# A six-layer transformer on one core: the next layer's first sequence prepared inside the last five feed-forward groups

## The chip, the cores and the metric

One core of a Trainium2 chip. The metric is the device time of one execution in microseconds (us), lower is better; the kernel before was run three times, and one further execution was profiled.

## What is computed

Four blocks, each with residual and layer norm, on 16 sequences of 256 tokens by 128 channels: a causal attention, an expert network, a lookback attention and, with three quarters of the time, a network of six layers. Only this last one is touched:

```python
for i in range(DEPTH):          # 6
    x = attn_layer(shift_tokens(x), Wqkv[i], q_scale[i], k_scale[i], Wo[i]) + x
    x = ffn_layer(shift_tokens(x), ln_g[i], ln_b[i], W1[i], b1[i], W2[i], b2[i]) + x

def attn_layer(x, Wqkv, qs, ksc, Wo):   # 16 heads of 64, windows of 32
    q, k, v = split(x @ Wqkv)           # 3 x 1024 columns
    q, k = l2norm(q) * qs, l2norm(k) * ksc
    q = q * cos * scale + rotate_half(q) * sin * scale      # k with 1/scale
    k = k * cos / scale + rotate_half(k) * sin / scale
    return local_attention(q, k, v) @ Wo    # each window sees itself and the one before

def ffn_layer(x, g, bln, W1, b1, W2, b2):
    xn = (x - mean) / sqrt(var + 1e-5) * g + bln
    a, gate = split(xn @ W1 + b1)           # 2 x 341
    return a * gelu(gate) @ W2 + b2
```

`shift_tokens` takes the second half of the channels from the token before. All data are float32.

## The kernel before

`l1_network` writes one program for each engine by hand; each runs in its own order, and semaphores (`after(engine, semaphore, count)`) hold them together. X, all sequences, stays in SBUF. One hardware loop (`Fori`) of six passes is one layer:

- **prologue** for sequence 0: PE turns x, projects eight chunks of q and k (`project_qk`, chunks 0 to 7, 512 columns each) and four of V, and turns the first four normed chunks (`turn_qk`); ACT copies and squares; DVE multiplies each chunk by the rotary tables (`rotate`) and sums its squares; POOL adds the rotary products (`add`) and multiplies by the inverse norms (`norm`), which ACT makes with ln and exp (`inverse_norms`). DVE makes the layer's rotary `tables` first.
- **attention** for 16 sequences: while sequence N is scored and weighed, N+1 is projected, rotated and normed.
- **feed forward** for eight groups of two sequences, here called **G0 to G7**. In group g, PE runs `hidden` three times (h0, h1, h2: two 128x512 matmuls each), `ff_out` of group g-1 (out: 24 matmuls and one bank of PSUM) and `ff_turn_normed` of group g+1 (turn: four transposes); ACT runs three gelus; POOL makes `rstd` of g+1 by a power and stages half of x of g+2; DVE's order is stats of g+1, gated 0, normalise g+1, gated 1, copy of normed g+1, add_ff of g-1 (two adds), gated 2. The order of one group on PE:

```python
hidden(M, p, 0, not prev)
hidden(M, p, 1, not prev)
if prev:
    ff_out(M - 1, 1 - p, g == 1)
if left:
    ff_turn_normed(M + 1, 1 - p)
hidden(M, p, 2, not prev)
```

SP issues all DMAs in order: a layer's attention weights (`after(sp, s_x, 2 * NB * l)`: all attention adds of the layer before), its feed-forward weights (after all groups of the layer before), for each sequence nine placements of V for the windows, and for each group a **shift** (two DMAs that bring the second half of the channels one token down, into `fxs`; stats wait for it). PSUM's eight banks are `pp` 0 to 3, `pS` and `pW` two each; chunks of q and k use `pp` 0 and 1 in turn, turn of group g `pp` 0 or 1, out `pp` 3.

PE waits at a layer's start for the last group's sum (`f_y`); POOL for two staged sequences of the new layer only for group 0 of the layer before. In the loop every semaphore count is worked out from the loop's register.

Of the kernel before, what the change touches and what calls it, by code (L numbers as in the profile page):

```python
# [20 lines left out]
P = 128  # L21
# [1616 lines left out]
def l1_network(nc, env, weights, consts):  # L1638
# [49 lines left out]
    with ExitStack() as ctx:  # L1688
# [124 lines left out]
        def layers(eng, attention, feed_forward, prologue, layer_start=None, on_pair=None):  # L1813
# [16 lines left out]
        def groups(eng, l, one):  # L1830

            def pair(i, first, last):
                for p in range(2):
                    one(l * NG + 2 * i + p, 2 * i + p, p, not (first and p == 0), 1 - p if last else 2)
            for i in range(NG // 2):
                pair(i, i == 0, i == NG // 2 - 1)

        @block.sync
        def _(sp):
# [6 lines left out]
            with sp.Fori(0, LAYERS) as l:  # L1846
# [3 lines left out]
                after(sp, s_x, 2 * NB * l)  # L1850
                sp.dma_start(wqkv[:, :], of("Wqkv").rearrange("o c n -> c (o n)")).then_inc(s_wa, 16)
                sp.dma_start(wo[:, :, :], of("Wo").rearrange("o (k p) n -> p (o k) n", p=P)).then_inc(s_wa, 16)
                sp.dma_start(qks[:, 0, :], of("q_scale").broadcast_to([P, D])).then_inc(s_wa, 16)
                sp.dma_start(qks[:, 1, :], of("k_scale").broadcast_to([P, D])).then_inc(s_wa, 16)
                after(sp, f_x, NG * l)
                sp.dma_start(w1[:, :], of("W1").rearrange("o c n -> c (o n)")).then_inc(s_wf, 16)
# [13 lines left out]
                sp.wait_ge(s_clear, 3)  # L1870
                with sp.Fori(0, NB // 2) as i:
                    for u in range(2):

                        N = l * NB + 2 * i + u
                        for j in range(NT):
                            after(sp, s_V, 4 * N + 2 * j + 2)
                            for f in range(2):
                                lo, hi = 64 * f, 64 * f + W
                                own = Vn[:, j, :].rearrange("p (c f n) -> p f c n", c=4, f=2)[:, f, :, :]

                                def place_v(to, rows, m, src):
                                    sp.dma_start(to[rows:rows + src.shape[0], u, m, :].rearrange(
                                        "p (c n) -> p c n", c=4), src).then_inc(s_vx[u], 16)

                                place_v(V, lo, 2 * j, own[0:64, :, :])
                                place_v(V, lo, 2 * j + 1, own[64:P, :, :])
                                place_v(Vx, hi, 2 * j, own[0:W, :, :])
                                place_v(Vx, lo, 2 * j + 1, own[W:P - W, :, :])
                                if j == 0:
                                    place_v(Vx, lo, 2, own[P - W:P, :, :])  # L1890
                for g in range(NG):
                    M, p, o = l * NG + g, g % 2, TG * g
                    after(sp, s_x, 2 * NB * l + 2 * GR * (g + 1))
                    held(sp, s_held)
                    after(sp, f_xn, M - 1)
                    held(sp, s_held)
                    sp.dma_start(fxs[1:P, p, :, C // 2:C], X[0:P - 1, o:o + TG, C // 2:C]).then_inc(f_sh[p], 16)
                    sp.dma_start(fxs[0:1, p, 1::NT, C // 2:C], X[P - 1:P, o:o + TG:NT, C // 2:C]).then_inc(f_sh[p], 16)
# [3 lines left out]
        def _(pool):  # L1902
# [41 lines left out]

            def prologue(N, l):
                after(pool, f_x, NG * (l - 1) + 1)
# [737 lines left out]
```

## Time and profile before

| | us |
|---|---|
| median of three runs (lowest, highest) | 4645.14 (4640.55, 4652.28) |
| the profiled execution | 4643.52 |
| its span, first to last instruction | 4641.7 |
| busy: PE, DVE, ACT, POOL | 4093.0, 3365.0, 2392.2, 2163.8 |
| mean granted clock of TensorE, share of 2.4 GHz | 0.961 |

A layer takes about 580 us (the first and the last of six loads of Wqkv start at 1087.9 and 3988.4); there are five ends of a layer with another behind it. The stretches below lie around the end of the first layer. In the rows below a table of stretches gives, for each stretch, its length, busy time and instructions of PE, PE's weight loads, DVE, ACT and POOL, the granted clock, the DMA engines' share and GB/s. A timeline row gives start, length, engine, source line, operation, output <- inputs, count, and in brackets the idle time before it and what ended it ("issue": nothing that the profile shows). Rows by source line give min/median/max ns.

### The profile page before, as it was taken

How to read it: one execution, taken by the hardware profiler on the slowest of the kernel's cores; microseconds unless marked ns; L12 is line 12 of the kernel's file. 1: busy time of each engine (PE TensorE's matmuls, PEld its weight loads, DVE VectorE, ACT ScalarE, POOL GpSimd, SP SyncE). 2: the span in 40 equal slices, each digit the busy share in tenths (PEclk: the TensorE clock that was granted, in tenths of full speed). 3: DMA queues.
4: the chain of work that ended last, by engine and by line, in shares of the span. 5: the costliest groups of instructions: out<-in, count | busy, mean ns of one | idle time of the engine just before them, and what ended most of it. 6: DMA issues, size and time to landing. Idle time of an engine off the chain costs nothing. (4 is left out here: it accounts for less than half of the span.)

```text
span 4641.7 us, 175927 instructions
## 1 busy us (share of the span) xinstructions
PE 4093.0 (88%) x68914; PEld 2806.2 (60%) x68915; DVE 3365.0 (72%) x7216; ACT 2392.2 (52%) x5386; POOL 2163.8 (47%) x2301
## 2 busy tenths in 40 slices
PE   7999749576999889998899989999889998899995
PEld 4566416454666656666566665666656666566663
DVE  4777450576888778887788877888778887788876
ACT  4666423123666546665366653666536665366651
POOL 2444300103566436664366643666436664366651
PEclk9999769798999999999999999999999999999998
DMA  1000003003333223332233322333223332223221
GB/s 41 5 5 3 1 21 98 8 0 85 66 71 66 47 65 70 66 68 49 65 70 64 71 48 65 67 67 69 50 65 66 68 68 51 64 64 71 62 57 43
DMA packets 478517, 249.52 MB, mean 54 GB/s; under 512 B 65782, under 2 KB 472516, under 8 KB 476740
## 3 DMA queue, kind: packets, MB, share of 16 engines
q1 hardware_dynamic: 477764, 238.93, 23.1%
q8 instruction: 539, 8.83, 0.8%
q14 instruction: 214, 1.75, 0.1%
HBM read 35.40 MB, written 4.19 MB: 9 GB/s over the span
## 5 line engine op out<-in xcount | busy, mean ns | idle before, releaser
L1921 POOL TENSOR_TENSOR n_pre<-n_tt 128x512 f32<-128x512 f32 x768 | 970.9, 1275 | 886.1 <-DVE n_tt L2394 886.1
L2394 DVE TENSOR_TENSOR n_tt<-n_pp,n_rot 128x1024 f32<-128x1024 f32 x768 | 922.2, 1220 | 378.6 <-ACT n_sq L2255 378.5
L1942 POOL TENSOR_TENSOR n_pre<-n_pre,n_rn 128x512 f32<-128x512 f32 x768 | 776.6, 1042 | 284.4 <-ACT n_rn L2263 284.4
L2021 PE MATMUL n_pp<-n_wqkv,n_xT 128*128 128x512 f32 x1536 | 787.9, 615 | 10.7 <-ACT n_xT L2250 10.4
L2255 ACT ACTIVATE n_sq<-n_pp 128x512 f32<-128x512 f32 x768 | 459.1, 598 | 595.5 <-PE n_pp L2021 584.7
L2401 DVE TENSOR_REDUCE n_ss<-n_sq 128x8 f32<-128x512 f32 x768 | 518.8, 676 | 0.0
L2275 ACT COPY n_qkT<-n_pp 128x512 f32<-128x512 f32 x768 | 436.6, 594 | 136.6 <-PE n_pp L2037 136.1
L2037 PE MATMUL n_pp<-ident,n_pre 128*128 128x128 f32 x3072 | 433.2, 274 | 19.7 <-POOL n_pre L1942 14.5
L2051 PE MATMUL n_pp<-n_wo,n_OT 128*128 128x128 f32 x3072 | 398.7, 283 | 58.1 <-ACT n_OT L2281 57.1
L2037 PEld LDWEIGHTS n_pp<-ident,n_pre 128*128 128x128 f32 x3072 | 360.3, 142 | 129.1 <-issue 125.4
L2051 PEld LDWEIGHTS n_pp<-n_wo,n_OT 128*128 128x128 f32 x3072 | 361.4, 193 | 103.6 <-ACT n_OT L2281 101.2
L2281 ACT COPY n_OT<-n_pp 128x512 f32<-128x512 f32 x384 | 206.5, 589 | 339.4 <-PE n_pp L2044 339.4
L2028 PE MATMUL n_pp<-n_wqkv,n_xT 128*128 128x512 f32 x768 | 366.3, 597 | 0.0
L2071 PEld LDWEIGHTS n_pS<-n_qkT 64*32 64x32 f32 x24576 | 254.6, 105 | 162.0 <-issue 161.8
L301 POOL TENSOR_TENSOR a_E<-a_E,a_ri 128x256 f32<-128x256 f32 (+1 forms) x256 | 211.4, 826 | 291.8 <-DVE a_ri L536 291.3
L2021 PEld LDWEIGHTS n_pp<-n_wqkv,n_xT 128*128 128x128 f32 x1536 | 250.7, 192 | 139.0 <-issue 111.3
L2096 PE MATMUL n_pW<-n_V,n_ET 64*32 64x64 f32 x12288 | 295.8, 225 | 28.5 <-issue 28.5
L2408 DVE TENSOR_REDUCE n_nm<-n_pS 128x8 f32<-128x512 f32 x384 | 247.3, 686 | 97.8 <-PE n_pS L2071 97.8
L2096 PEld LDWEIGHTS n_pW<-n_Vx,n_ET 64*32 64x32 f32 x12288 | 249.7, 105 | 106.7 <-issue 106.7
L2071 PE MATMUL n_pS<-n_qkT 64*32 64x64 f32 (+1 forms) x24576 | 287.7, 222 | 23.5 <-issue 23.5
L2096 PE MATMUL n_pW<-n_Vx,n_ET 64*32 64x64 f32 x12288 | 290.1, 225 | 16.5 <-issue 11.6
L2431 DVE TENSOR_TENSOR n_On<-n_pW,n_ri 128x512 f32<-128x512 f32 x384 | 246.2, 683 | 43.4 <-PE n_pW L2096 41.7
(246 smaller groups left out, 7016.9 us busy)
## 6 DMA issues: line engine op xcount, KB each, us to landing
n_V<-n_Vn SPq DMA_DIRECT2D x768, 128.0 KB, 2.6
n_Vx<-n_Vn SPq DMA_DIRECT2D x384, 128.0 KB, 2.5
n_Vx<-n_Vn SPq DMA_DIRECT2D x576, 64.0 KB, 2.2
n_wqkv<-in_L_ffn_Wqkv SPq DMA_DIRECT2D x6, 1536.0 KB, 6.7
e_w<-in_L_ffn_w SPq DMA_DIRECT2D x32, 256.0 KB, 3.0
n_fxs<-X SPq DMA_DIRECT2D x48, 127.0 KB
m_Y<-e_ye SPq DMA_DIRECT2D x64, 64.0 KB, 2.1
n_wo<-in_L_ffn_Wo SPq DMA_DIRECT2D x6, 512.0 KB, 7.3
```

Of the source, the lines that this page charges most:

```text
L1921: nc.gpsimd.tensor_tensor(d, s[0], s[1][:, :, ::-1, :], ALU.add).then_inc(s_add, 1)
L1942: nc.gpsimd.tensor_tensor(d, d, bcast(rn[:, j, t, 8 * half:8 * half + 8], 2, D), ALU.mult).then_inc(s_kn, 1)
L2021: nc.tensor.matmul(pp[:, c % 2, :], xT[:, j * P:(j + 1) * P], wqkv[:, t * I + 512 * half:t * I + 512 * half + 512], start=True, stop=True) ...
L2028: nc.tensor.matmul(pp[:, bank, :], xT[:, j * P:(j + 1) * P], wqkv[:, 2 * I + 512 * half:2 * I + 512 * half + 512], start=True, stop=True). ...
L2037: last = nc.tensor.transpose(pp[:, bank, g * P:(g + 1) * P], pre[:, j, t, o:o + P], ident[:, :])
L2051: last = nc.tensor.matmul(pp[:, bank, 0:C], OT[:, j, k % 2, k // 2, :], wo[:, k, :], start=(k == 0), stop=(k == I // P - 1))
L2071: last = nc.tensor.matmul(pS[W * w:W * w + W, e, i * 2 * W + o:(i + 1) * 2 * W], qkT[r:r + D, 0, i, q:q + W], qkT[r:r + D, 1, i, lo:q + W] ...
L2096: last = nc.tensor.matmul(pW[W * w:W * w + W, f, o:o + D], ET[r:r + D, e, c, W * w:W * w + W], v[r:r + D, u, m, o:o + D], start=True, stop ...
L2255: nc.scalar.activation(sq[:, c % 2, :], pp[:, c % 2, :], ACT.Square).then_inc(s_sq, 1)
L2275: nc.scalar.copy(qkT[:, t, 4 * half:4 * half + 4, j * P:(j + 1) * P], pp[:, bank, :].rearrange("p (g q) -> p g q", g=4)).then_inc(s_qkT, 1)
L2394: nc.vector.tensor_tensor(tt[:, c % 4, :, :].rearrange("p s (h d) -> p s h d", d=D), bcast(pp[:, c % 2, :].rearrange("p (h d) -> p h d", d ...
L2401: nc.vector.tensor_reduce(ss[:, j, t, 8 * half:8 * half + 8], sq[:, c % 2, :].rearrange("p (h d) -> p h d", d=D), AX.X, ALU.add).then_inc( ...
```

## The change

The prologue of every layer but the first leaves the start of the layer and is written out inside groups G2 to G7 of the layer before (`more` is true where a next layer follows). The loop covers five layers, starts with the attention and ends with the groups; the sixth layer is written out behind it without the moved work. Per engine:

- SP: next layer's attention weights behind shift 1 and ahead of shift 2, V placements of its first sequence behind shift 7, then its feed-forward weights.
- PE: in G3 the turn of x and chunks 0 and 1, in G4 to G6 one V chunk and two q/k chunks each, in G7 the last V chunk, four `turn_qk` and the turn of the second sequence's x. The turn of normed x always uses bank 2.
- ACT: the copies and squares that go with these, between the gelus; the table set for ln and exp is loaded behind the last gelu.
- DVE: tables at the end of G2, rotation and sum of chunk 0 in G3, of 1 to 3 in G4, 4 and 5 in G5, 6 and 7 in G6.
- POOL: stages in G2, adds 0 and 1 in G4; 2 and 3, the clamp and the inverse norms by a power (`power_norms`, 128x32, in place of ACT's ln and exp) in G5; four norms and adds 4 and 5 in G6; 6 and 7 in G7.

```diff
-            with eng.Fori(0, LAYERS) as l:
+            def whole(l, more):
                 layer[0] = l
-                if layer_start:
-                    layer_start(l)
-                prologue(l * NB, l)
                 for i in range(NB // 2):
                     pair(l, i, i == 0, i == NB // 2 - 1)
-                feed_forward(l, l * NG)
+                feed_forward(l, l * NG, more)
+            if layer_start:
+                layer_start(0)
+            prologue(0, 0)
+            with eng.Fori(0, LAYERS - 1) as l:
+                whole(l, True)
+            whole(LAYERS - 1, False)
...
 # SP
+            def whole(l, more):
+                with sp.Fori(0, NB // 2 - 1) as i:
+                    values(l * NB + 2 * i + 1, 1)
+                    values(l * NB + 2 * i + 2, 0)
+                values(l * NB + NB - 1, 1)
+                shift(l, 0)
+                shift(l, 1)
+                if more:
+                    attention_weights(l + 1)
+                for g in range(2, NG):
+                    shift(l, g)
+                if more:
+                    values(l * NB + NB, 0)
+                    ff_weights(l + 1)
...
 # POOL
+            def power_norms(N):
+                clamp_squares(N, 0)
+                after(pool, s_clamp, 2 * N + 1)
+                nc.gpsimd.tensor_tensor(rn[:, 0, :, :].rearrange("p t h -> p (t h)"),
+                                        ss[:, 0, :, :].rearrange("p t h -> p (t h)"),
+                                        neghalf[:, 0:2 * H], ALU.pow).then_inc(s_rn, 1)
+                pool.sem_inc(s_ln, 1)
...
                 if left == 2:
                     ff_stage(M + 2, g + 2, p)
+                if more and g == 2:
+                    after(pool, f_x, NG * layer[0] + 1)
+                    stage(N, 0, 0)
+                    stage(N + 1, 1, 1)
+                if more and g == 4:
+                    add(N, 0)
+                    add(N, 1)
+                if more and g == 5:
+                    add(N, 2)
+                    add(N, 3)
+                    power_norms(N)
+                if more and g == 6:
+                    for r in range(4):
+                        norm(N, 0, r)
+                    add(N, 4)
+                    add(N, 5)
+                if more and g == 7:
+                    add(N, 6)
+                    add(N, 7)
...
 # PE, attention: the first sequence's waits
+                    if not prev and not j:
+                        after(pe, s_qkT, 8 * N + 3)
...
+                        if not prev and not j:
+                            after(pe, f_y, NG * layer[0])
                         project_v(N + 1, 2 * j + 1, bank("v", 2 * j + 1, 1))
...
 # PE, one group
                 hidden(M, p, 0, not prev)
+                if more and g == 3:
+                    pe.wait_ge(s_wa, W_A * (layer[0] + 2))
+                    turn_x(N, 0, 2)
+                if more and 3 < g:
+                    if not p:
+                        after(pe, f_y, M - 1)
+                    project_v(N, g - 4, 3 - p)
+                if more and 3 < g < 7:
+                    project_qk(N, 2 * g - 6)
                 hidden(M, p, 1, not prev)
                 if prev:
+                    if more and g in (4, 6):
+                        after(pe, s_V, 4 * N + g - 3)
                     ff_out(M - 1, 1 - p, g == 1)
+                if more and g == 3:
+                    project_qk(N, 0)
                 if left:
+                    if more and g == 3:
+                        after(pe, s_xT, N + 1)
+                    if more and g == 5:
+                        after(pe, s_V, 4 * N + 2)
+                    if g == 0:
+                        after(pe, s_x, 2 * NB * (layer[0] + 1))
-                    ff_turn_normed(M + 1, 1 - p)
+                    ff_turn_normed(M + 1, 2)
+                if more and g == 7:
+                    after(pe, s_t, 8 * N + 7)
+                    turn_qk(N, 0, 0)
+                    after(pe, s_t, 8 * N + 8)
+                    turn_qk(N, 1, 1)
                 hidden(M, p, 2, not prev)
+                if more and 3 <= g < 7:
+                    project_qk(N, 2 * g - 5)
+                if more and g == 7:
+                    after(pe, s_qkT, 8 * N + 1)
+                    turn_qk(N, 2, 0)
+                    after(pe, s_V, 4 * N + 4)
+                    turn_qk(N, 3, 2)
+                    after(pe, s_qkT, 8 * N + 2)
+                    turn_x(N + 1, 1, 1)
...
 # ACT, one group
                 gelu(M, p, 0)
+                if more and g == 3:
+                    copy_x(N, 2)
+                if more and 3 < g:
+                    copy_v(N, 0, g - 4, 3 - p, (layer[0] + 1) * (NB // 2))
+                if more and 3 < g < 7:
+                    square(N, 2 * g - 6)
                 gelu(M, p, 1)
+                if more and g == 3:
+                    square(N, 0)
+                if more and g == 7:
+                    copy_qk(N, 0, 0)
+                    copy_qk(N, 1, 1)
                 gelu(M, p, 2)
+                if more and 3 <= g < 7:
+                    square(N, 2 * g - 5)
+                if more and g == 7:
+                    nc.scalar.preload_act_table_set("natural_log_exp_and_others")
+                    copy_qk(N, 2, 0)
+                    copy_qk(N, 3, 2)
+                    copy_x(N + 1, 1)
...
 # DVE, one group
                 gated(M, p, 0)
+                if more and g == 4:
+                    rotate(N, 1)
+                    sum_squares(N, 1)
                 if left:
                     normalise(M + 1, 1 - p)
                 gated(M, p, 1)
+                if more and 3 < g < 7:
+                    rotate(N, 2 * g - 6)
+                    sum_squares(N, 2 * g - 6)
                 if left:
-                    copy_normed(M + 1, 1 - p)
+                    copy_normed(M + 1, 1 - p, 2)
                 if prev:
                     add_ff(M - 1, g - 1)
                 gated(M, p, 2)
+                if more and g == 2:
+                    tables(layer[0] + 1)
+                if more and g == 3:
+                    rotate(N, 0)
+                    sum_squares(N, 0)
+                if more and 3 < g < 7:
+                    rotate(N, 2 * g - 5)
+                    sum_squares(N, 2 * g - 5)
```

## Rows read from the trace of the kernel before

**Rows 1.** Table of stretches: group G2 of the first layer; the prologue after it
```profile
1628.00:1636.40 8.40, 8.40 (x41) 5.20 (x40) 6.91 (x20) 2.06 (x3) 1.36 (x2) 1.00 0.06 14
...
1682.50:1704.00 21.50, 16.93 (x46) 8.28 (x46) 13.86 (x17) 11.12 (x22) 13.14 (x12) 0.84 0.54 115
```

**Rows 2.** Timeline of DVE: group G2 and the first row of G3
```profile
1628.05 0.86 DVE L2482 BATCH_NORM_STATS2 n_st<-n_fxs 128x6 f32<-128x128 f32 x4
...
1631.08 1.16 DVE L2495 TENSOR_SCALAR n_xn<-n_fxs,n_mv,n_rstd 128x128 f32<-128x128 f32 x4 [0.43 <-POOL n_rstd L1983]
...
1633.54 0.81 DVE L2505 TENSOR_SCALAR n_xnT<-n_pp,n_lng,n_lnb 128x512 f32<-128x512 f32 x1 [0.31 <-PE n_pp L2214]
...
1636.43 0.86 DVE L2482 BATCH_NORM_STATS2 n_st<-n_fxs 128x6 f32<-128x128 f32 x4
```

**Rows 3.** Timeline of PE: h1, out and turn of G2
```profile
1628.23 1.10 PE L2195 MATMUL n_pS<-n_xnT,n_w 128*128 128x512 f32 x2
...
1630.02 2.84 PE L2206 MATMUL n_pp<-n_w,n_hT 128*128 128x128 f32 x24
1632.69 0.60 PE L2214 MATMUL n_pp<-ident,n_xn 128*128 128x128 f32 x4
```

**Rows 4.** Timeline of PE: turn in G1, the last out, the next layer's start
```profile
1624.31 0.60 PE L2214 MATMUL n_pp<-ident,n_xn 128*128 128x128 f32 x4
...
1678.08 2.94 PE L2206 MATMUL n_pp<-n_w,n_hT 128*128 128x128 f32 x24 [1.56 <-DVE n_hT L2512]
1682.76 0.43 PE L2014 MATMUL n_pp<-ident,n_xs 128*128 128x128 f32 x2 [1.74 <-DVE n_ysum L2518]
...
1704.04 1.96 PE L2021 MATMUL n_pp<-n_wqkv,n_xT 128*128 128x512 f32 x4 [0.81 <-ACT n_xT L2250]
```

**Rows 5.** Timeline of DVE: last attention add; tables, rotations and first maxima after
```profile
1608.66 0.29 DVE L2438 TENSOR_TENSOR X<-n_pp,X 128x128 f32<-128x128 f32 x1 [2.65 <-PE n_pp L2051]
...
1685.07 0.76 DVE L2385 TENSOR_TENSOR n_rot<-n_rot_c,n_qks 128x256 f32<-128x256 f32 x2 [2.59 <-issue]
1686.84 1.23 DVE L2394 TENSOR_TENSOR n_tt<-n_pp,n_rot 128x1024 f32<-128x1024 f32 x1 [1.01 <-ACT n_sq L2255]
...
1688.57 1.21 DVE L2394 TENSOR_TENSOR n_tt<-n_pp,n_rot 128x1024 f32<-128x1024 f32 x1
...
1709.16 1.29 DVE L2408 TENSOR_REDUCE n_nm<-n_pS 128x8 f32<-128x512 f32 x2 [0.42 <-PE n_pS L2071]
```

**Rows 6.** Timeline of SP's queue: a shift's second DMA; first and last attention weight
```profile
1615.07 6.43 SPq L1898 DMA_DIRECT2D n_fxs<-X  x1
...
1656.74 0.35 SPq L1851 DMA_DIRECT2D n_wqkv<-in_L_ffn_Wqkv  x1
...
1658.41 2.35 SPq L1854 DMA_DIRECT2D n_qks<-in_L_ffn_k_scale  x1
```

**Rows 7.** DMA issues of the page: count, KB each, median us to landing
```profile
n_V<-n_Vn SPq DMA_DIRECT2D x768, 128.0 KB, 2.6
```

**Rows 8.** Costliest groups of the page, POOL's two: busy, mean ns, idle before
```profile
L1921 POOL TENSOR_TENSOR n_pre<-n_tt 128x512 f32<-128x512 f32 x768 | 970.9, 1275 | 886.1 <-DVE n_tt L2394 886.1
...
L1942 POOL TENSOR_TENSOR n_pre<-n_pre,n_rn 128x512 f32<-128x512 f32 x768 | 776.6, 1042 | 284.4 <-ACT n_rn L2263 284.4
```

**Rows 9.** Timelines of POOL and DVE in two earlier stages; POOL's last power by line
```profile
162.10 0.61 POOL L301 TENSOR_TENSOR a_E<-a_E,a_ri 128x256 f32<-128x256 f32 x1
162.17 0.88 DVE L130 TENSOR_SCALAR X<-a_z,a_mv,a_rstd 128x128 f32 x2 [0.73 <-POOL a_rstd L295]
...
827.29 0.70 POOL L1130 TENSOR_TENSOR s_rstd<-s_mv,neghalf 128x2 f32<-128x2 f32 x1 [3.42 <-DVEq L1191]
827.46 1.38 DVE L1172 TENSOR_SCALAR s_hot<-s_iota,s_sib,s_svb 128x256 f32<-128x256 f32 x4 [0.30 <-DVE s_mv L1189]
...
L2584 POOL TENSOR_TENSOR z_rstd<-z_mv,neghalf x1: 5427/5427/5427, 4624.3 to 4624.3; 128x32 f32<-128x32 f32 x1
```

**Rows 10.** Instructions of gelu's line (L2354): count, min/median/max ns
```profile
L2354 ACT ACT_TABLE_LOAD  x6: 1283/1283/1283, 1610.4 to 4526.4; - x6
```

More of the change, by code:

```diff
@@ L1854, in _, with ff_weights, of @@
                 sp.dma_start(qks[:, 1, :], of("k_scale").broadcast_to([P, D])).then_inc(s_wa, 16)
+            def ff_weights(l):
+                def of(name):
+                    return weights[name][bass.ds(l, 1)]
                 after(sp, f_x, NG * l)
+                held(sp, s_held)
                 sp.dma_start(w1[:, :], of("W1").rearrange("o c n -> c (o n)")).then_inc(s_wf, 16)
@@ L1868, in _ @@
                 sp.dma_start(b2[:, :], of("b2").broadcast_to([P, C])).then_inc(s_wf, 16)
[L1870 to L1898, printed above, removed]
+            def values(N, u):
+                for j in range(NT):
+                    after(sp, s_V, 4 * N + 2 * j + 2)
+                    for f in range(2):
+                        lo, hi = 64 * f, 64 * f + W
+                        own = Vn[:, j, :].rearrange("p (c f n) -> p f c n", c=4, f=2)[:, f, :, :]
+                        def place_v(to, rows, m, src):
+                            sp.dma_start(to[rows:rows + src.shape[0], u, m, :].rearrange(
+                                "p (c n) -> p c n", c=4), src).then_inc(s_vx[u], 16)
+                        place_v(V, lo, 2 * j, own[0:64, :, :])
+                        place_v(V, lo, 2 * j + 1, own[64:P, :, :])
+                        place_v(Vx, hi, 2 * j, own[0:W, :, :])
+                        place_v(Vx, lo, 2 * j + 1, own[W:P - W, :, :])
+                        if j == 0:
+                            place_v(Vx, lo, 2, own[P - W:P, :, :])
@@ new lines, in shift @@
+            def shift(l, g):
+                M, p, o = l * NG + g, g % 2, TG * g
+                after(sp, s_x, 2 * NB * l + 2 * GR * (g + 1))
+                held(sp, s_held)
+                after(sp, f_xn, M - 1)
+                held(sp, s_held)
+                sp.dma_start(fxs[1:P, p, :, C // 2:C], X[0:P - 1, o:o + TG, C // 2:C]).then_inc(f_sh[p], 16)
+                sp.dma_start(fxs[0:1, p, 1::NT, C // 2:C], X[P - 1:P, o:o + TG:NT, C // 2:C]).then_inc(f_sh[p], 16)
+            def whole(l, more):
[12 more added lines that the diff above has]
+                    ff_weights(l + 1)
@@ L1899, in l1_network @@
+            attention_weights(0)
+            ff_weights(0)
+            sp.wait_ge(s_clear, 3)
+            values(0, 0)
+            with sp.Fori(0, LAYERS - 1) as l:
+                whole(l, True)
+            whole(LAYERS - 1, False)
         W_A, W_F = 16 * 4, 16 * 12
@@ L1955, in prologue @@
                     add(N, c)
-                after(pool, f_x, NG * l)
-                held(pool, s_held)
             def attention(N, u, b, prev, nxt, nxt2):
+                if not prev:
+                    after(pool, f_x, NG * layer[0] - NG + 2)
+                elif b == 1:
+                    after(pool, f_x, NG * layer[0])
                 if nxt2:
@@ L2107, in prologue @@
             def prologue(N, l):
-                after(pe, f_y, NG * l)
                 before = []
@@ L2208, in ff_out, with ff_turn_normed, ff_one @@
                 last.then_inc(f_o, 1)
[L2210 removed]
+            def ff_turn_normed(M, bank):
                 after(pe, f_xn, M + 1)
[L2212 removed]
+                after(pe, f_xnT, M)
                 for t in range(TG):
[L2214 removed]
+                    last = nc.tensor.transpose(pp[:, bank, t * P:(t + 1) * P], xn[:, t, :], ident[:, :])
                 last.then_inc(f_T3, 1)
[L2217 removed]
+            def ff_one(M, g, p, prev, left, more):
+                N = (layer[0] + 1) * NB
@@ L2227, in feed_forward @@
+            def feed_forward(l, M0, more):
                 pe.wait_ge(s_wf, W_F * (l + 1))
-                groups(pe, l, ff_one)
+                groups(pe, l, ff_one, more)
                 ff_out(M0 + NG - 1, 1, False)
```

40 lines of the change are left out of this document (19 added, 21 removed).

## Prediction

> **What bounds the kernel now.** First the table of stretches, then PE and DVE in order of time, around the end of the first of the six layers (1609 to 1709 us); the other four ends of a layer repeat it. In a feed-forward group PE is busy for the whole 8.40 us, DVE for 6.91 [rows 1]: G2 starts on DVE at 1628.05, G3 at 1636.43 [rows 2], and in these 8.38 us DVE waits 0.43 for POOL's rstd and 0.31 for PE's turn [rows 2], so its own work takes 7.6. On PE h1 takes 1.79 (1628.23 to 1630.02) and out 2.67 (to 1632.69) [rows 3]. Then the layer ends, and both run dry: PE's last out starts 1.56 us after h2, the next turn of x 1.74 after that out [rows 4], DVE stands 2.59 us with nothing to wait for before the tables [rows 5], and the prologue (1682.5 to 1704) goes at a granted clock of 0.84 where the groups have 1.00 (2.4 GHz) [rows 1]. Maxima of the new layer's first sequence start at 1709.16 [rows 5]. So FF groups are limited by PE, with DVE 0.8 us behind it; the end of a layer by latency. PE has no room in the groups: what is moved costs there what it costs, and only idle time can be won.
>
> **The change part by part.** I lay out the stretch from DVE's start of G2 (1628.05) to those maxima, 81.1 us before. (In group g DVE begins with the statistics of group g+1.)
>
> SP first: the load of the next layer's attention weights now stands ahead of shift 2 and waits for the last attention add. Behind it in SP's queue are shifts 2 to 7; DVE's stats of G2 (the first thing in its G1) wait for shift 2, and everything on DVE behind them. That add starts at 1608.66 [rows 5] and takes 0.3. The four issues took 4.0 us (1656.74 to 1660.76; at least 4 x 0.35 = 1.4) [rows 6]; a shift's second DMA needs 6.43, its first like another issue 0.35 to 2.35, 0.7 taken [rows 6]; it lands 0 to 2.6 later (a V placement's [rows 7]), 1.5 taken. 1609.0 + 4.0 + 0.4 + 7.1 + 1.5 = 1622.0. Normalise starts 3.03 after stats do (1628.05 to 1631.08) and takes 1.16 [rows 2]: 1626.2. PE's turn, now at 1624.31 behind an out [rows 4], then starts at 1626.3. So 2.0 us late; 0 with 1.4 and 0, 3.1 with 4.0 and 2.6. Shift 3 ends at 1627.6, and lands before its stats (1630.1): SP has caught up.
>
> Each rotation with its sum of squares costs DVE 1.73 (1686.84 to 1688.57 [rows 5]), a projection PE 0.9 (1.96 for two [rows 4]). Group by group, as DVE sees it:
> - G2, from 1630.1: 7.6, both waits and the tables' 0.76 [rows 5]: 9.1, to 1639.2.
> - G3 is PE's: 8.4, turn of x 0.2 (half a turn), two projections 1.8: 10.4, to 1649.6.
> - G4: DVE 7.6 + 3 x 1.73 = 12.8 (PE 8.4 + 2.7 is less; both waits are covered), to 1662.3.
> - G5, G6: 7.6 + 2 x 1.73 + the wait for rstd, 0.43: 11.5 each, to 1673.8 and 1685.3.
> - G7: PE, from the copy of normed 7 (3.9 before G6 ends, that is add_ff, gated and one rotation: 1681.4): three h 5.4, V 0.9, out 2.67, two turns 0.9 (0.60 each [rows 3], overlapped): 1691.3. The three later turns lie inside the wait for gelu and gated, 1.56 before [rows 4], 1.7 here; out 2.67: 1695.7.
> - The loop's jump: PE 1.74 [rows 4] (DVE's 2.59 runs beside the first projection and its square and ends within 0.4 of them), masks 0.5 (estimate: bf16, half a projection or less), then projection to maxima as now, 1704.04 [rows 4] to 1709.16 [rows 5], 5.1: **1703.0, 6.1 us earlier**.
>
> Costed at nothing: ACT's copies and squares (3.9 us of a group's 11, its gelus need 2.1 [rows 1]); if late, they hold rotations one for one. POOL's eight adds, four norms (1.28 and 1.04 [rows 8]) and a power of 128x32 (5.43 [rows 9]) are 20 us in over 50 of G3 to G7. rstd 7 stands behind that power in POOL's queue; the power ends 2 us before G5 does, rstd is due 2 us into G6; without this cover DVE's normalise would wait the difference. The new waits of PE on V's copies, on xT and on the two qkT banks are over at least 0.5 us before; the moved wait on the last sum (f_y) guards only a V projection 2 us later; behind each stand h1, out or scores. The ff weights and V placements on SP are needed half a sequence later.
>
> Now what the change puts side by side for the first time: POOL's adds and norms with DVE's normalise (four tensor_scalars, SBUF to SBUF) and with add_ff's second add (two SBUF inputs). The row nearest to it: in the first stage a tensor_scalar pair that started 0.07 after a POOL multiply of 0.61 took 0.88, up to 0.34 behind the multiply's end [rows 9]; a pair at normalise's pace takes 0.6 (1.16 for four [rows 2]). I read that as a POOL tensor_tensor holding such an instruction up to its own end. Under a power it doesn't: four tensor_scalars that started 0.17 into one of 0.70 took 1.38 [rows 9], no more than 0.35 apiece. Hence the power is costed at nothing; if it held, add_ff's second add in G5 would stand 1.1 until the power's end.
> How four in a row fare against a queue of POOL instructions no row shows. Likeliest they take turns: one DVE instruction after each POOL instruction, since POOL's next has been waiting when DVE's first ends.
> - G4: normalise meets the end of add 0 (0.4) and add 1: 1.1 late.
> - G5: stage and clamp (0.8 together, an estimate between nothing and a norm apiece) and adds 2 and 3 stand between its four: 2.2.
> - G6: the four norms: 4 x 1.04 less the 1.16 it takes anyway: 3.0.
> Together **6.3**. Lower end 0.2 + 0.2 + 1.0 and 0.4 at add_ff, 1.8 (DVE keeps its turn once it has it); 0 if nothing is held; upper end 10.9 (POOL keeps it through its queue: 1.6, 2.9 and, with norms and adds 4 and 5, 6.4). DVE is the bound of G4 to G6, so it passes on. They take turns in my sum, as between two equal queues.
>
> The Trainium skill (SBUF — State Buffer, section Who interferes with whom) says that GpSimd and such a VectorE instruction share a port pair as an exclusive lock, and that the loser fully blocks for the whole instruction. The multiply's row agrees. The power's row does not; by the page that second add in G5 would stand, and the sum would be 4651.
> The clock: PE idles 2 us in G1, up to 3 elsewhere. If G1, 10 us, then ran at the prologue's 0.84 [rows 1], it would be 1.6 longer; 0 to 1.6, taken 0.5; PE's later gaps lie beside longer work of DVE.
> The last layer stands alone: the fifth end falls through without a jump: 1.9 less, once (0 to 2.6, DVE's [rows 5]).
>
> Sum: -6.1 + 6.3 + 0.5 = +0.7, five times, +3.5, less 1.9: +1.6 on the profiled execution's 4643.5 (span 4641.7 and 1.8 around it; 1.6 under the median of the three): **4645**, as good as no change. With shift 2 on time it is 4635, with the latest landing 4651.
>
> **The rivals.**
> - DVE keeps its turn: -6.1 + 1.8 + 0.5 = -3.8, five times, less 1.9: 4622 (4612 to 4628 by the shift). For it: a DVE instruction starts before the one ahead is recorded as ended (four in 1.16, 0.33 each). Against: POOL's instructions stand in a row as closely. If nothing is held at all: 4614; the multiply's row speaks against it.
> - Slower: POOL keeps its turn. In G6 normalise then stands behind four norms and two adds, 6.7 us, while PE waits with its turn; -6.1 + 10.9 + 0.5 = +5.3, five times, less 1.9: 4668. It decides from the point where holds exceed 6.1 an end. For it: POOL's rows follow each other without a gap. Against: the held pair, which had waited longest, went on at once at the multiply's end [rows 9].
> - The squares sit between gelus and might need tables loaded, 1.28 each [rows 10], sixteen an end; most of it lies under DVE's work, but in G3 gelu 2 and gated come 1.2 later: 4651. No row has a square among gelus.
> The Trainium skill (ScalarE: Activation LUTs, section Table sets: the hidden batching unit) counts relu, copy, identity and abs as in every set and does not name square there. By a strict reading the loads would come, and the time with them would be this rival's.
>
> **How the numbers follow.** They take turns 0.52 (its own range 4635 to 4658, the squares' and the power's price in it), DVE keeps 0.28, nothing held 0.06, POOL keeps 0.14. 0.3% is 14 us, about what a measurement of this kernel can tell. Below 4629.6: nearly all of DVE keeps, nothing held, a little of the first: 0.33. Above 4657.4: POOL keeps, and the first with every price at its top: 0.17. Between: 0.50. The range runs from DVE keeps with shift 2 on time, 4612, to POOL keeps, 4670.
>
> **What would show it.** A rotation's pace of 1.73 and DVE without waits in G4; group lengths near 13.9, 13.7 and 14.5 (12.8, 11.5, 11.5 if nothing is held); normalise at 2 to 4 us in G5 and G6, ending after POOL's adds and norms, against 1.16; stats of G2 near 1622 in this layer with a wait for shift 2; no second load of gelu's table; the prologue's stretch gone, with 1.7 us of idle PE at the jump. If normalise stays at 1.2 to 2, the first rival holds; if it is over 6, the second. Wrong at the root would be groups longer than this at an unheld DVE: then PE or ACT chains were misjudged.

## Result, and the profile after

| | us | ratio to the kernel before |
|---|---|---|
| before, median of the same session | 4647.5 | |
| changed kernel, median of four runs (lowest, highest) | 4687.2 (4684.1, 4698.5) | 1.0091, 95% interval 1.0069 to 1.0113 |
| profiled execution, before and after | 4643.5, 4684.6 | |

The change costs about 40 us, 0.9%; the forecast was 4645, with 4670 as its upper end. To find the 41 us between the two profiled executions I cut each into stretches by three rows of DVE: the first maxima of a layer, its last attention add, and the adds before and after its last attention sequence.

| stretch, from the profiled executions | before | after | difference in all |
|---|---|---|---|
| start to first maxima of layer 0 | 1126.2 | 1130.2 | +4.0 |
| attention stage, mean of six | 483.2 | 485.5 | +13.7 |
| of that the last sequence, mean of six | 15.1 | 17.0 | +11.3 |
| layer end: last attention add to the next first maxima, mean of five | 99.9 | 104.5 | +23.0 |
| the rest | | | +0.4 |

The code of the first line is the same in both, and in the ten profiled executions with at most nine instructions put in ahead of it the stretch takes from 1117.9 to 1133.9; its 4 us mean nothing. The other two are to be explained.

**The layer end.** SP's queue after the first layer's attention (start, length, line, output <- input):

```profile
1616.66 0.36 SPq L1857 DMA_DIRECT2D n_wqkv<-in_L_ffn_Wqkv  x1
1617.22 0.40 SPq L1858 DMA_DIRECT2D n_wo<-in_L_ffn_Wo  x1
...
1619.06 1.13 SPq L1860 DMA_DIRECT2D n_qks<-in_L_ffn_k_scale  x1
1620.51 0.70 SPq L1906 DMA_DIRECT2D n_fxs<-X  x1
1621.26 8.51 SPq L1907 DMA_DIRECT2D n_fxs<-X  x1
1630.10 0.69 SPq L1906 DMA_DIRECT2D n_fxs<-X  x1
1630.84 6.50 SPq L1907 DMA_DIRECT2D n_fxs<-X  x1
```

The weights wait for the last attention add (1616.11) and take 3.5 us of issue; shift 2's second DMA (L1907, 0.5 KB, behind the 127 KB of L1906) then holds the queue for 8.51 us, where the next one needs 6.50 and the one in [rows 6] 6.43. On DVE (last attention add, statistics of G2 and G3, normalise of G4, G5 and G6 by their place, the second add of add_ff in G5, the next first maxima):

```profile
1616.11 0.29 DVE L2555 TENSOR_TENSOR X<-n_pp,X 128x128 f32<-128x128 f32 x1 [2.66 <-PE n_pp L2112]
...
1632.00 0.87 DVE L2599 BATCH_NORM_STATS2 n_st<-n_fxs 128x6 f32<-128x128 f32 x4 [6.40 <-DMA n_fxs<-X]
...
1641.86 0.86 DVE L2599 BATCH_NORM_STATS2 n_st<-n_fxs 128x6 f32<-128x128 f32 x4
...
1665.25 2.16 DVE L2612 TENSOR_SCALAR n_xn<-n_fxs,n_mv,n_rstd 128x128 f32<-128x128 f32 x4
...
1677.19 3.10 DVE L2612 TENSOR_SCALAR n_xn<-n_fxs,n_mv,n_rstd 128x128 f32<-128x128 f32 x4 [0.44 <-POOL n_rstd L2024]
...
1684.36 0.69 DVE L2638 TENSOR_TENSOR X<-n_ysum,n_b 128x512 f32<-128x512 f32 x1
...
1690.06 4.06 DVE L2612 TENSOR_SCALAR n_xn<-n_fxs,n_mv,n_rstd 128x128 f32<-128x128 f32 x4 [0.43 <-POOL n_rstd L2024]
...
1720.28 1.29 DVE L2525 TENSOR_REDUCE n_nm<-n_pS 128x8 f32<-128x512 f32 x2
```

DVE stands 6.40 us for shift 2's landing. PE, which needs the normalised group for its turn, stands too, and its next two pairs of h2 run at half pace (1.91 and 1.87 us where 1.02 is usual):

```profile
1635.95 1.12 PE L2278 MATMUL n_pp<-ident,n_xn 128*128 128x128 f32 x4 [5.61 <-DVE n_xn L2612]
1636.87 1.91 PE L2259 MATMUL n_pS<-n_xnT,n_w 128*85 128x512 f32 x2
1638.57 1.87 PE L2260 MATMUL n_pW<-n_xnT,n_w 128*85 128x512 f32 x2
1640.28 1.02 PE L2259 MATMUL n_pS<-n_xnT,n_w 128*128 128x512 f32 x2
```

The table of stretches puts the granted clock there beside it (columns as in [rows 1]: the stretch, its length, busy time of PE, its weight loads, DVE, ACT and POOL, granted clock, DMA share, GB/s):

```profile
1635.90:1641.90 6.00, 5.95 (x12) 2.62 (x12) 3.56 (x6) 0.68 (x1) 0.00 (x0) 0.64 0.08 17
1641.90:1651.20 9.30, 9.30 (x45) 5.92 (x45) 7.66 (x22) 2.59 (x4) 2.04 (x4) 1.00 0.08 18
```

After 5.61 us without work the granted clock is 0.64 of 2.4 GHz over the stretch (it starts at the 1.2 GHz level and comes back to the full one). DVE begins G2, with the statistics of G3, 25.75 us after the last attention add (before: 19.39, from 1608.66 to 1628.05 [rows 2, 5]), and on the mean of the five ends 25.6 against 19.1. From there on the new end is *shorter* than the old one, 78.9 us against 80.8.

**The last attention sequence.** Its instructions are the same in both kernels and in the same order. PE's rows in it that begin after idle time which no wait explains, before and then after:

```profile
1590.00 0.21 PE L2096 MATMUL n_pW<-n_V,n_ET 64*32 64x64 f32 x1 [0.36 <-issue]
1594.02 0.66 PE L2071 MATMUL n_pS<-n_qkT 64*32 64x64 f32 x41 [2.37 <-issue]
```

```profile
1596.70 0.24 PE L2157 MATMUL n_pW<-n_V,n_ET 64*32 64x64 f32 x2 [1.42 <-issue]
1600.72 0.85 PE L2132 MATMUL n_pS<-n_qkT 64*32 64x64 f32 x35 [2.54 <-issue]
```

2.73 us before, 3.96 after, at other places in a run of 516 PE instructions (258 small matmuls with their weight loads) in which nothing waits. The next turn of the attention outputs also takes 1.97 us, not 1.47.

### The profile page after: what moved, and what is told of

It is laid out like the page before. It is cut to its first block and busy times, and to the rows that moved or that the text cites. A ratio compares the mean times of both kernels' runs of the same rounds, so it can differ in the third digit from the quotient of the medians.

```text
span 4682.8 us, 175103 instructions
## 1 busy us (share of the span) xinstructions
PE 4116.5 (88%) x68914; PEld 2825.9 (60%) x68915; DVE 3390.5 (72%) x7216; ACT 2386.6 (51%) x5376; POOL 2190.4 (47%) x2306
## 3 DMA queue, kind: packets, MB, share of 16 engines
q8 instruction: 541, 8.86, 0.8%
## 5 line engine op out<-in xcount | busy, mean ns | idle before, releaser
L2112 PEld LDWEIGHTS n_pp<-n_wo,n_OT 128*128 128x128 f32 x3072 | 364.4, 195 | 101.1 <-ACT n_OT L2379 100.6
```

The costliest lines, as they stand in the source:

```text
L2112: last = nc.tensor.matmul(pp[:, bank, 0:C], OT[:, j, k % 2, k // 2, :], wo[:, k, :], start=(k == 0), stop=(k == I // P - 1))
```

## Experiments

Numbers behind a median are its ratio to the kernel before, with the 95% interval; stretches are from each run's profiled execution.

| run | median, ratio | layer end, mean (5) | attention, mean (6) | last sequence, mean: looped five / sixth |
|---|---|---|---|---|
| before | | 99.9 | 483.2 | 15.3 / 14.3 |
| changed kernel | 4687.2, 1.0091 | 104.5 | 485.5 | 17.1 / 16.3 |
| shift 2 first | 4632.3, 0.9984 (0.9965 to 1.0002) | 95.9 | 485.1 | 17.4 / 16.6 |
| POOL waits | 4642.6, 1.0007 (0.9986 to 1.0028) | 97.3 | 485.1 | 17.0 / 16.7 |
| both | 4603.9, 0.9927 (0.9905 to 0.9949) | 90.3 | 484.1 | 16.3 / 16.4 |
| last layer alone | 4642.1, 1.0006 (0.9996 to 1.0016) | 100.3 | 483.5 | 14.9 / 16.4 |
| loads split | 4677.2, 1.0076 (1.0053 to 1.0098) | 103.4 | 486.0 | 17.1 / 16.0 |
| shift in two pieces | 4645.8, 1.0007 (0.9991 to 1.0023) | 96.5 | 485.2 | 16.9 / 16.0 |
| both, PE code +9 | 4600.8, 0.9899 (0.9856 to 0.9942) | 90.7 | 484.0 | 14.5 / 16.3 |
| both, PE code +137 | 4623.9, 0.9951 (0.9933 to 0.9970) | 91.1 | 486.5 | 13.3 / 14.4 |
| before, PE code +247 | 4682.6, 1.0072 (1.0042 to 1.0103) | 100.6 | 487.0 | 16.9 / 17.6 |
| all of it | 4609.1, 0.9923 (0.9906 to 0.9939) | 91.1 | 485.3 | 15.2 / 16.5 |

### Shift 2 ahead of the weights

```diff
                 shift(l, 1)
+                shift(l, 2)
                 if more:
                     attention_weights(l + 1)
-                for g in range(2, NG):
+                for g in range(3, NG):
```

> The changed kernel with one line moved: on SP the load of the next layer's attention weights stands behind shift 2 instead of ahead of it. Theory A (shift 2, late behind the weights and the last attention add, is the mis-sized step: DVE begins G2 6.4 us later after the last attention add than in the kernel before): that comes back at each of five layer ends, about 32 us, so 4655, and the statistics of group 2 start some 10.3 us after the last attention add as in the kernel before, not 15.9. Rival B (the stall only hides other waits, of DVE held by POOL and of PE at a lower granted clock, which then show up in G2 to G6): less than 10 us comes back, over 4677. The holds of normalise in G4, G5 and G6 (2.2, 3.1 and 4.1 us) stay as they are under both.

4632.3: with the changed kernel at 1.0091 and this one at 0.9984 some 50 us come back, more than the 32. DVE in the first layer's end (its last attention add starts at 1619.13):

```profile
1619.34 0.86 DVE L2600 BATCH_NORM_STATS2 n_st<-n_fxs 128x6 f32<-128x128 f32 x4
1628.56 0.86 DVE L2600 BATCH_NORM_STATS2 n_st<-n_fxs 128x6 f32<-128x128 f32 x4
1636.94 0.86 DVE L2600 BATCH_NORM_STATS2 n_st<-n_fxs 128x6 f32<-128x128 f32 x4
```

No wait for a shift is left: the statistics of G2 start 9.43 us after the add, those of G3 17.81 (15.89 and 25.75 in the changed kernel). The 7.9 us there are the wait of 6.40 and 1.5 in the group with PE at half pace (9.86 us long, here 8.38); the mean end is 8.6 shorter. My 32 had counted the wait alone. Shift 3, now behind the weights, takes 7.25 us for its second DMA and is still in time. Theory A holds.

### POOL waits until normalise has ended

```diff
+                if more and 3 < g < 7:
+                    after(pool, f_xn, M + 2)
                 if more and g == 4:
                     add(N, 0)
```

> The changed kernel with one wait added on POOL: in G4, G5 and G6 its adds and norms start only when DVE's normalise of that group has ended. Theory A (POOL's instructions and the four of normalise take turns, 1.0 + 1.9 + 2.9 us an end, and DVE passes it on): normalise is back at 1.2 us in all three groups, some 5.8 us an end come back, 29 in all: 4658. Rival B (the hold moves to whatever DVE does next, rotation, sum of squares or add_ff, or rstd 7 comes late behind the power): normalise at 1.2, but under 10 us come back, over 4677.

4642.6, about 39 us back. Normalise of G4, G5 and G6:

```profile
1662.53 1.10 DVE L2614 TENSOR_SCALAR n_xn<-n_fxs,n_mv,n_rstd 128x128 f32<-128x128 f32 x4
...
1673.41 1.17 DVE L2614 TENSOR_SCALAR n_xn<-n_fxs,n_mv,n_rstd 128x128 f32<-128x128 f32 x4 [0.44 <-POOL n_rstd L2024]
...
1684.35 1.11 DVE L2614 TENSOR_SCALAR n_xn<-n_fxs,n_mv,n_rstd 128x128 f32<-128x128 f32 x4 [0.43 <-POOL n_rstd L2024]
```

1.1 to 1.2 us, as without POOL's work, and the mean end is 7.2 shorter, more than the 5.8 of theory A. G4 takes 12.09 us here and 13.15 there, G5 10.94 and 12.88, G6 12.03 and 14.31: 5.3 together. From G7 to the maxima it is 17.0 and 19.1 on the mean of the five ends, another 2.0, which I had not expected. The wait for shift 2, 6.40, is as in the changed kernel. The turns that POOL and DVE take in the changed kernel can be read in its trace: in G6 POOL's four norms run from 1690.00 to 1694.04 without a gap, and DVE's four from 1690.06 to 1694.12, one after each norm; POOL's next two adds follow at 1693.99, and DVE doesn't stand behind them.

```profile
1680.29 5.46 POOL L1980 TENSOR_TENSOR n_rn<-n_ss,neghalf 128x32 f32<-128x32 f32 x1
...
1690.00 4.04 POOL L1974 TENSOR_TENSOR n_pre<-n_pre,n_rn 128x512 f32<-128x512 f32 x4
1693.99 3.72 POOL L1953 TENSOR_TENSOR n_pre<-n_tt 128x512 f32<-128x512 f32 x3
```

The power above (to 1685.75) held nothing: the second add of add_ff started at 1684.36 in it and took its 0.69.

PE pays for the held normalise of G6 as well. Its turn there (first row below) stands 2.24 us in the changed kernel, and in all five ends the granted clock is then at the 1.2 GHz level for 3.4 us (second row: G6 of the first end). With POOL waiting (last row) the turn follows without a wait, and in no end does the clock fall in G6. The run with shift 2 first separates the two: three of its ends have the 2.24 us without the fall of the clock, and take 13.8 us in G6 and 18.1 on the mean from G7 to the maxima; the fourth has both, and takes 14.3 and 18.8. By that the clock is some 1.2 us of an end.

```profile
1694.18 0.66 PE L2278 MATMUL n_pp<-ident,n_xn 128*128 128x128 f32 x4 [2.24 <-DVE n_xn L2612]
...
1687.40:1701.70 14.30, 12.06 (x46) 6.74 (x45) 13.14 (x25) 3.25 (x5) 9.32 (x9) 0.88 0.00 0
...
1686.06 0.60 PE L2280 MATMUL n_pp<-ident,n_xn 128*128 128x128 f32 x4
```

### Both

> Both edits together, the load behind shift 2 and POOL's wait for normalise. Theory A (two separate costs in different groups, which add up): 32 and 29 us come back, 4626, that is 21 us faster than the kernel before. Rival B (one hides behind the other, or PE's own work sets the groups' length): the sum comes out at the better of the two alone, 4655 or more.

The two edits above in one kernel: 4603.9, ratio 0.9927, 36 us faster than before. Against the changed kernel's 1.0091 some 76 us came back, of the 50 and 39 that the edits gave singly: two costs that nearly add up, theory A, and more than its 61, since each edit alone had given more. The layer end is now 9.6 us shorter than before the change.

### The last layer alone

The same on every engine and on SP; of the diff only the loop is shown.

```diff
-            with eng.Fori(0, LAYERS) as l:
+            with eng.Fori(0, LAYERS - 1) as l:
+                whole(l)
+            whole(LAYERS - 1)
```

> The kernel before with the last of its six layers written out behind a loop over five, on every engine and on SP, nothing moved. By the prediction one loop jump is saved: 1.9 us less, 4645. Rival: code that stands elsewhere is supplied to PE at other moments; the last attention sequence of a layer, which took 2.1 us longer in the changed kernel in each of the six layers with the same instructions, moves here too, 5 to 13 us slower.

No difference to be measured, 1.0006. The fifth end is 0.7 us shorter than the other four (1.9 expected), and the written-out layer's last sequence takes 16.4 us, where the looped ones take 14.9, though both are the same instructions of one kernel. That is the rival, at its smallest: what changes is where the code lies.

### Where PE's code lies

In the compiled programs an instruction is 64 bytes. The changed kernel's page counts 541 packets of together 8.86 MB in the instruction queue, 16 KB each, or 256 instructions:

```profile
q8 instruction: 541, 8.86, 0.8%
```

In the compiled programs the run of 516 begins 22 instructions behind a multiple of 256 in the kernel before (24 in the looped layers of the run above), 13 behind in the changed one. Two runs move nothing but that, by semaphore increments on PE that nobody waits for (the comment is not in the code):

```diff
             pairs = [None]
+            for _ in range(9):          # 247 in the kernel before
+                held(pe, s_held)
             pe.wait_ge(s_clear, 3)
```

> The kernel with both edits, with nine more semaphore increments on PE ahead of the layers' loop, run once while PE stands waiting for the first layer's memsets; nothing else. They move PE's code by nine instructions, so that the 516 matmul instructions without a wait in the looped layers' last sequence lie as far behind a multiple of 256 instructions (the 16 KB of one instruction transfer) as in the kernel before: 22, not 13. Theory A (the 2 us that the last attention sequence takes longer is PE's instruction supply, set by where its code lies): that sequence goes from 16 to 17.4 us back to about 15.1 in the five looped layers, with PE's stalls there 0.36 and 2.4 as in the kernel before; the written-out sixth stays as it is; 5 to 9 us in all, 4596. Rival B (something that the change moved holds it, a wait on ACT or a transfer): it stays at 16 to 17.4, and 4604.

> The kernel before, with 247 semaphore increments on PE ahead of the layers' loop, nothing else: the 516 matmul instructions of its last sequence then lie 13 behind a multiple of 256 instructions, as in the changed kernel. Theory A (instruction supply): the last sequence goes from 15.1 to about 17 us in all six layers, with PE's stalls there 1.1 to 1.4 and 2 to 2.5; 9 to 13 us slower, ratio 1.0025. Rival B: 15.1 as before, ratio 1.000 (the increments themselves lie in a wait; if they don't, they cost a few us once).

With nine increments the looped layers' last sequence falls to 13.5 to 15.0 us, the sixth stays at 16.3. In the kernel before with 247 it rises to 16.0 to 17.8 in all six, and PE's stalls are about the changed kernel's, 1.70 and 2.51 us:

```profile
1620.48 0.25 PE L2096 MATMUL n_pW<-n_V,n_ET 64*32 64x64 f32 x2 [1.70 <-issue]
1624.50 0.87 PE L2071 MATMUL n_pS<-n_qkT 64*32 64x64 f32 x36 [2.51 <-issue]
```

The traces show the link itself. Around the stalls of the first layer's last sequence, packets of the instruction queue end at 1588.53 and 1592.60 in the kernel before, and PE goes on at 1590.00 and 1594.02; in the changed kernel they end at 1595.29 and 1599.26, and PE goes on at 1596.70 and 1600.72. It is so everywhere: in the attention stages of all twelve traces each of the 826 stalls of PE over 0.3 us that no wait explains ends 1.2 to 1.7 us after such a packet (a moment picked at random there lies so in about one case of ten). And where the run of 516 shows two stalls, they stand 256 instructions apart.

So the last sequence's 2 us are PE's instruction supply: theory A, shown in both directions. Two things went otherwise. The 247 increments weren't free: they follow each other every 0.15 us, and PE's first turn of layer 0 comes 23.4 us after DVE's first tables row (1103.39 to 1126.77), where before it is 0.2 us. That is most of the 35 us in that run; without it, 12 remain, as expected. (In its profiled execution, 13 us above its median, attention lost 3.8 us a layer, 1.9 of it in the last sequence.) And the nine increments moved the whole run by no more than its noise (ratio 0.9899 after 0.9927, with intervals that overlap): the last sequence gained 1.8 us a looped layer, the rest of the attention stage lost 1.3.

With 137 increments in place of nine:

> The kernel with both edits and 137 increments ahead of PE's loop: the last sequence's runs lie 150 and 6 behind a multiple of 256, in the written-out layer 79 and 190. Theory A: PE's stalls in the last sequence stand at other places and sum to something else than 3.4 to 4.0, all five looped layers alike; between 10 us faster and 10 slower than the kernel with both edits. Rival B: same as that kernel, 4604.

Again other stalls: the last sequence takes 13.3 us, but the stretch from its end to the last attention add 13.7 where the other versions have 9.4, and the attention stage as a whole 486.5. The kernel is 20 us slower than with both edits alone, and 23 slower than with nine increments in the same session, where 10 either way was expected; about 6 of them are the increments, by PE's first turn. What a place of the code gains in one sequence it can lose in others; I moved it by three distances only and did not look for the best.

The Trainium skill (Runtime: NRT & Kernel Launch, section Instruction fetch mechanics) says that instructions come in blocks of 16 KiB, 256 instructions, the next one while the current one runs, and that crossing a boundary is mostly hidden. The block size agrees with the 16 KB packets here and with the 256 instructions from one stall to the next. That it is hidden doesn't hold where PE runs small matmuls with no wait among them: 2.7 us of stalls before and 4.0 after in a sequence of 15 to 17.

### What of the weights holds shift 2

In short (arguments cut to `...`, the comment is not in the code):

```diff
-                sp.dma_start(wqkv[:, :], ...)     # 1.5 MB, and wo, 0.5 MB: now behind shift(l, 2)
-                sp.dma_start(wo[:, :, :], ...)
                 sp.dma_start(qks[:, 0, :], ...)
                 sp.dma_start(qks[:, 1, :], ...)
```

> The changed kernel with SP's load of the next layer's attention weights cut in two: the wait for the last attention add and the two small scale loads stay ahead of shift 2, the two large ones (2 MB) go behind it. Theory A (shift 2's second transfer, 8.5 us where the others take 6.45, and its landing stand behind the 2 MB in the queue): that transfer is back at 6.4 to 6.5, and the statistics of group 2 start about 12.2 us after the last attention add, where the changed kernel has 15.9 (2.1 for the transfer, 0.7 for the landing, 0.9 for two issues fewer ahead); G2 comes 4 to 5.5 us earlier, five times, 4660 to 4667. Rival B (the wait for the last add, or the scale loads with their many small pieces, hold the transfer): it stays at 8 or more, statistics at 14.9 or later, about 5 us in all: 4682.

SP's queue, then DVE's statistics of G2 and G3:

```profile
1612.49 0.69 SPq L1911 DMA_DIRECT2D n_fxs<-X  x1
1613.24 6.49 SPq L1912 DMA_DIRECT2D n_fxs<-X  x1
1619.93 0.34 SPq L1864 DMA_DIRECT2D n_wqkv<-in_L_ffn_Wqkv  x1
1620.47 0.39 SPq L1865 DMA_DIRECT2D n_wo<-in_L_ffn_Wo  x1
1621.20 0.71 SPq L1911 DMA_DIRECT2D n_fxs<-X  x1
1621.96 11.46 SPq L1912 DMA_DIRECT2D n_fxs<-X  x1
```

```profile
1621.78 0.87 DVE L2608 BATCH_NORM_STATS2 n_st<-n_fxs 128x6 f32<-128x128 f32 x4 [0.63 <-DMA n_fxs<-X]
...
1635.67 0.87 DVE L2608 BATCH_NORM_STATS2 n_st<-n_fxs 128x6 f32<-128x128 f32 x4 [5.42 <-DMA n_fxs<-X]
```

The mechanism is theory A's: without the 2 MB ahead shift 2 is back at 6.49 us and waited for 0.63, and the statistics start 11.0 us after the last add. The time is not: shift 3 now stands behind the 2 MB, takes 11.46, and DVE waits 5.42 for it. The wait went one shift on, and the kernel is at 4677. I had not asked what the moved loads would stand in front of.

### A shift in two pieces

While a shift's second DMA holds SP's queue, the DMA engines show 18 GB/s and a share of 0.08 (the one of [rows 6] in the kernel before; columns as above):

```profile
1615.10:1621.50 6.40, 6.40 (x12) 2.58 (x11) 3.57 (x13) 1.37 (x2) 0.89 (x1) 0.73 0.08 18
```

By the share that is the pace of about one engine of 16, and 127 KB at 18 GB/s are 7 us: what moves there is the first DMA's 127 KB, and the second, of 0.5 KB, stands behind it. The Trainium skill (DMA: Bandwidth & Descriptors, section Why a DMA increments its semaphore by 16 and not by 1) says that such a transfer is split over the largest number of engines up to 16 that divides its outer dimension, and that 127 partitions get one; the row agrees. So, with SP's order as in the changed kernel:

```diff
-                sp.dma_start(fxs[1:P, p, :, C // 2:C], X[0:P - 1, o:o + TG, C // 2:C]).then_inc(f_sh[p], 16)
+                sp.dma_start(fxs[1:113, p, :, C // 2:C], X[0:112, o:o + TG, C // 2:C]).then_inc(f_sh[p], 16)
+                sp.dma_start(fxs[113:P, p, :, C // 2:C], X[112:P - 1, o:o + TG, C // 2:C]).then_inc(f_sh[p], 16)
```

> The changed kernel, SP's order as it is (weights ahead of shift 2), but each shift's 127-partition transfer is cut into one of 112 partitions and one of 15. Theory A (a shift moves its 127 KB at 18 GB/s, with a DMA busy share of 0.06 to 0.08, about one of 16 engines, which is where its 6.45 us come from and why it stands so long behind 2 MB: cut so, it uses more of them): a shift's last transfer falls from 6.45 to under 3 us, shift 2's from 8.5 to under 5, and the statistics of group 2 start 9.5 to 11.5 us after the last attention add, not 15.9; with the turn of G2 no longer at a lower granted clock 5 to 8 us an end come back, 25 to 40: 4647 to 4662. Rival B (the time is the issue's own on SP, or shift 2 waits for the 2 MB however it is cut): the transfers stay at 6 us or the statistics at 14 or later; under 10 us come back.

```profile
1615.06 0.65 SPq L1906 DMA_DIRECT2D n_fxs<-X  x1
1615.76 0.93 SPq L1907 DMA_DIRECT2D n_fxs<-X  x1
1616.74 0.68 SPq L1908 DMA_DIRECT2D n_fxs<-X  x1
```

```profile
1610.52 0.29 DVE L2556 TENSOR_TENSOR X<-n_pp,X 128x128 f32<-128x128 f32 x1 [2.65 <-PE n_pp L2113]
...
1621.25 0.87 DVE L2600 BATCH_NORM_STATS2 n_st<-n_fxs 128x6 f32<-128x128 f32 x4 [1.23 <-DMA n_fxs<-X]
```

The last piece holds SP's queue for 0.68 us, not 8.51, and behind the same 2 MB the statistics of G2 start 10.73 us after the last add, waiting 1.23. 4645.8, within the intervals as good as shift 2 first, with the order left as the change has it. With its 127 KB cut, the second DMA (the last row, still 0.5 KB) no longer stands. The 6.4 us of a shift, and most of its delay, are the drain of 127 KB at the pace of about one engine.

Last, the same cut in the kernel with both edits and nine increments:

> The kernel with shift 2 first, POOL's wait and PE's code moved by nine instructions, and with the shifts cut in two as well. No shift is waited for in that kernel any more, so by theory A the cut brings nothing further: 4601 within 10. Rival: shift 3, behind the weights, still held something: up to 5 us faster.

4609.1: nothing further, as expected, since no shift is waited for there. The versions with both edits and at most nine increments, 4601 to 4609, are the fastest here; among them the runs don't separate.

## Why the prediction was wrong

- **Shift 2: right wait, wrong size.** That the weights ahead of it make shift 2 late was in the sum, with DVE's statistics 13.3 us after the last add and G2 2.0 late, 0 to 3.1. They came after 15.9, and G2 6.5 us late on the mean of the five ends. The term that failed is the shift's second DMA: I took 6.43 [rows 6] as fixed, and bounded only issue and landing. Its length is not its own but the drain of the first DMA's 127 KB, which run at the pace of about one engine, and behind 2 MB it is 8.51, with 2.2 more to the landing where I took 1.5. The trace of before would have said so: 18 GB/s in a shift.
- **The clock behind it.** I took 0.5 us in G1, 1.6 at most (10 us of work at 0.84 would be 1.9 longer, not 1.6); with PE idle for 5.61 us it is 1.5 on top of the longer wait in the first end, 1.0 on the mean. Together with the shift: 6.5 an end for 2.5, 20 us in five.
- **The moved work: right in the sum, in part by luck.** From G2's start to the maxima I forecast 1.8 us less an end and 1.9 once at the fall-through, 2.2 on the mean; it is 1.9 less. Groups: G2 9.37 us (forecast 9.1), G3 10.09 (10.4), G4 13.15 (13.9), G5 12.88 (13.7), G6 14.31 (14.5). The five groups are together 1.8 shorter than forecast. The stretch from G7 to the maxima took 18.6 for 17.7 in the first end and is 1.7 longer on the mean of the five: PE's wait and lower clock in G6, which I put beside longer work of DVE and so at nothing, and the half pace behind two jumps stretch it. The two errors cancel.
- **They take turns: right.** Normalise is 1.0, 1.9 and 2.9 us late (forecast 1.1, 2.2, 3.0); the two rivals that DVE or POOL keeps its turn would have had it take about 2.2 or over 6 us in G6, against 4.06. The price, for which the sum had 6.3 us an end, is 5.3 by the three groups, and it came back when POOL waited.
- **The power: right.** It held nothing in 5.46 us. By the rule of the Trainium skill on the shared port (SBUF — State Buffer, section Who interferes with whom) the add of add_ff would have stood until 1685.75; the measurement decides against it for this instruction.
- **The squares: right at no cost.** Gelu's line (L2452) has six table loads in six layers, as in [rows 10]:

```profile
L2452 ACT ACT_TABLE_LOAD  x6: 1283/1283/1283, 1617.9 to 4567.1; - x6
```

- **The loop's jump.** PE stood 1.60 us there in the first end (1.74 forecast), none in the fifth. Not in the sum: behind two of the four jumps PE ran at half pace, and its four projections took 3.47 and 3.58 us, not 1.89. The second end, with that, and the fifth, without a jump, in PE's timeline of the changed kernel:

```profile
2305.54 0.75 PE L2120 MATMUL n_pS<-n_win,n_eye 128*128 128x512 bf16 x2 [1.77 <-issue]
2306.08 3.47 PE L2082 MATMUL n_pp<-n_wqkv,n_xT 128*128 128x512 f32 x4
...
4075.00 0.60 PE L2120 MATMUL n_pS<-n_win,n_eye 128*128 128x512 bf16 x2
4075.43 1.88 PE L2082 MATMUL n_pp<-n_wqkv,n_xT 128*128 128x512 f32 x4
```

- **Missing altogether: the attention stage.** I counted nothing there, because nothing in it changed. Its last sequence took 2 us more in each of six layers, 11 of the 13.7 us, by where PE's code came to lie; for the other 2.4 I have no experiment. The whole chain of the slower rival (POOL keeps its turn, 4668) was beside the point.

The miss of 39.5 us (4684.6 for 4645.1 on the profiled execution) is thus 20 of shift 2 and the clock, 13.7 of attention, 4 of the stages before the layers, which vary as much by themselves, and 1 to 2 of the rest.

## What to carry to other kernels

Whatever is put into a queue ahead of another transfer is costed by bytes and by the engines that each of them uses, and then followed to whoever stands behind it; a transfer's time read from a quiet queue is a lower bound. What a change moves can pay as forecast and still lose to one late transfer, so a version with that transfer put first is worth a run before the idea is given up. Where PE runs hundreds of small matmuls with no wait among them, a change elsewhere in its program can move the time by some us a loop pass; compare the idle rows without a cause before looking for one.

## What the runs showed of the hardware

- A transfer of 127 KB on 127 partitions within SBUF ran at 18 GB/s, and the 0.5 KB DMA issued behind it held SP's queue for 6.4 to 6.5 us, 7.25 to 11.46 behind 2 MB of loads; with the 127 partitions cut into 112 and 15, all three took 0.65 to 0.93 us of the queue each.
- PE stalls of 0.36 to 2.5 us stood at other places when nothing but the position of its code changed, by 9 to 247 instructions; all 826 over 0.3 us in the attention stages ended 1.2 to 1.7 us after a 16 KB packet of the instruction queue.
- Semaphore increments on PE followed each other every 0.15 us: 247 of them took 37.9 us, of which 23 fell behind the wait that PE has there anyway.
- Queued POOL adds and norms and a row of DVE tensor_scalars on SBUF went one for one; a POOL power of 5.46 us held no DVE instruction beside it, not even an add with both inputs in SBUF.
